# Six of fourteen down products as three rounded passes, with the sums kept channel by token

## What was changed

The sums of the down products are now kept channel by token: the weights are the stationary side and the 512 tokens of the chunk the moving side. Eight chunks use one float32 matmul each. Six chunks (places 1, 3, 5, 7, 9, 11 in the order) use three float32r passes: ScalarE rounds the gated chunk into `gh`, and VectorE or GpSimd (three chunks each) writes the rest into `gl`. After the last chunk of a block ScalarE copies the bank to `yx`, PE transposes it in four parts, and ScalarE copies it again. The down weights of the six chunks are split once, in the fill. The recurrence state `hs` and `wc_sb` have 128 rows, of which the 96 added ones are zero. The residual `xres` holds 12 blocks in a ring, so the loads of the last four wait for stores. The lists of all engines are reordered; of the lists the first part of PE's steady step is shown.

```diff
+XR = 12
+SPLIT = (1, 3, 5, 7, 9, 11)
+LOW_DVE = (1, 5, 9)
+LOW_POOL = (3, 7, 11)
+NSP = len(SPLIT)
...
-        xres = sb("xres", [P, NB * TB])
+        xres = sb("xres", [P, XR * TB])
...
-        wc_sb = sb("wc_sb", [NS, D])
+        wc_sb = sb("wc_sb", [P, D])
...
-        wd_sb = sb("wd_sb", [P, NJ, D])
+        wd_sb = sb("wd_sb", [P, NJ - NSP, D])
+        wd_hi, wd_lo = sb("wd_hi", [P, NSP * D], F32R), sb("wd_lo", [P, NSP * D], F32R)
...
+        def own(b):
+            return xres[:, b % XR * TB:(b % XR + 1) * TB]
...
-        lam, bu, hs = sb("lam", [NS, TB]), sb("bu", [NS, TB]), sb("hs", [NS, 2, TB])
+        c_zero = sem("c_zero")
+        lam, bu, hs = sb("lam", [NS, TB]), sb("bu", [NS, TB]), sb("hs", [P, 2, TB])
...
+        place = {j: n for n, j in enumerate([ORDER[k] for k in SPLIT] + [ORDER[k] for k in range(NJ) if k not in SPLIT])}
+        gh, gl = sb("gh", [P, TB], F32R), sb("gl", [P, TB], F32R)
+        x_hi, x_lov, x_lop = sem("x_hi"), sem("x_lov"), sem("x_lop")
+        x_yt, x_t = sem("x_yt"), sem("x_t")
+
+        def x_gated(eng, b, k):
+            j = ORDER[k]
+            if j < JE:
+                after(eng, x_gc, JE * b + j + 1)
+            else:
+                after(eng, x_gu, NJ * b + k + 1)
+
+        def x_parted(eng, b, k):
+            if k in LOW_DVE:
+                after(eng, x_lov, len(LOW_DVE) * b + LOW_DVE.index(k) + 1)
+            else:
+                after(eng, x_lop, len(LOW_POOL) * b + LOW_POOL.index(k) + 1)
+
+        def x_freed(eng, b, k):
+            s = SPLIT.index(k)
+            after(eng, x_d, NJ * b + SPLIT[s - 1] + 1 if s else NJ * (b - 1) + SPLIT[-1] + 1)
+
+        def x_hi_act(act, b, k):
+            m = rows(ORDER[k])
+            x_gated(act, b, k)
+            x_freed(act, b, k)
+            act.activation(gh[0:m, :], gc[0:m, k % 3, :], ACT.Copy).then_inc(x_hi, 1)
+
+        def x_low(eng, b, k, done):
+            m = rows(ORDER[k])
+            after(eng, x_hi, NSP * b + SPLIT.index(k) + 1)
+            x_freed(eng, b, k)
+            eng.tensor_tensor(gl[0:m, :], gc[0:m, k % 3, :], gh[0:m, :].bitcast(F32), ALU.subtract).then_inc(done, 1)
...
         def x_down_pe(pe, b, k):
             j = ORDER[k]
+            m, w = rows(j), place[j]
             if b == 0 and k == 0:
                 after(pe, l_down, 16)
-            if j < JE:
-                after(pe, x_gc, JE * b + j + 1)
-            else:
-                after(pe, x_gu, NJ * b + k + 1)
             if k == 0:
                 bank_pe(pe, 4)
-            m = rows(j)
-            src = gc[0:m, k % 3, :]
+            if k in SPLIT:
+                if b == 0:
+                    after(pe, s_wsplit, 6)
+                x_parted(pe, b, k)
+                c = slice(w * D, (w + 1) * D)
+                pe.matmul(banks[4][:, :], wd_lo[0:m, c], gh[0:m, :], start=False, stop=True, skip_group_check=True)
+                pe.matmul(banks[4][:, :], wd_hi[0:m, c], gl[0:m, :], start=False, stop=True, skip_group_check=True)
+                pe.matmul(banks[4][:, :], wd_hi[0:m, c], gh[0:m, :], start=False, stop=True,
+                          skip_group_check=True).then_inc(x_d, 1)
+            else:
+                x_gated(pe, b, k)
+                pe.matmul(banks[4][:, :], wd_sb[0:m, w - NSP, :], gc[0:m, k % 3, :],
+                          start=(k == 0), stop=True, skip_group_check=True).then_inc(x_d, 1)
+            emptied[4] = ((x_yt, b + 1),)
+
+        def x_turn_pe(pe, b):
+            after(pe, x_yt, b + 1)
+            bank_pe(pe, 4)
             for i in range(TPB):
-                ins = pe.matmul(banks[4][:, i * P:(i + 1) * P], src[:, i * P:(i + 1) * P], wd_sb[0:m, j, :],
-                                start=(k == 0 and i == 0), stop=True, skip_group_check=True)
-            ins.then_inc(x_d, 1)
+                ins = pe.transpose(banks[4][:, i * P:(i + 1) * P], yx[:, i * P:(i + 1) * P], ident)
+            ins.then_inc(x_t, 1)
...
+        def split_down_act(act):
+            act.wait_ge(l_split, 16)
+            act.activation(wd_hi[:, :], wstage[:, 0:NSP * D], ACT.Copy).then_inc(s_wsplit, 1)
+
+        def split_down_pool(pool):
+            pool.wait_ge(s_wsplit, 5)
+            pool.tensor_tensor(wd_lo[:, :], wstage[:, 0:NSP * D], wd_hi[:, :].bitcast(F32), ALU.subtract).then_inc(s_wsplit, 1)
+
+        def x_yt_act(act, b):
             act.wait_ge(x_d, NJ * (b + 1))
             after(act, X.tmp, b)
+            after(act, X.ybn, b)
+            act.activation(yx[:, :], banks[4][:, :], ACT.Copy).then_inc(x_yt, 1)
+
+        def x_y_act(act, b):
+            act.wait_ge(x_t, b + 1)
             act.activation(yx[:, :], banks[4][:, :], ACT.Copy).then_inc(x_y, 1)
...
         def load_x(sp, b, done):
-            sp.dma_start(blk(xres, b), blk(x, b)).then_inc(done, 16)
+            if b >= XR:
+                sp.wait_ge(s_out, 16 * (b - XR + 1))
+            sp.dma_start(own(b), blk(x, b)).then_inc(done, 16)
...
-                sp.dma_start(blk(out, b), blk(xres, b)).then_inc(s_out, 16)
+                if b > 0:
+                    sp.wait_ge(s_out, 16 * b)
+                sp.dma_start(blk(out, b), own(b)).then_inc(s_out, 16)
...
+            pool.memset(hs[:, :, :], 0.0).then_inc(c_zero, 1)
...
             def steady(i):
+                if has(i - 1):
+                    x_down_pe(pe, i - 1, 10)
+                if has(i + 4):
+                    a_query_pe(pe, i + 4)
                 if has(i + 5):
                     a_state_pe(pe, i + 5)
-                if has(i + 4):
-                    a_query_pe(pe, i + 4)
+                if has(i):
+                    x_hidden_pe(pe, i, 0)
+                if has(i - 1):
+                    x_down_pe(pe, i - 1, 11)
+                    x_down_pe(pe, i - 1, 12)
                 if has(i + 5) and (i + 5) % 2:
                     a_turn_pe(pe, i + 5)
+                if has(i):
+                    r_weights_pe(pe, i)
+                if has(i - 1):
+                    x_down_pe(pe, i - 1, 13)
                 if has(i + 2):
                     c_front_pe(pe, i + 2)
-                if has(i):
-                    x_hidden_pe(pe, i, 0)
-                    r_weights_pe(pe, i)
-                if has(i - 1):
-                    x_down_pe(pe, i - 1, 12)
-                    x_down_pe(pe, i - 1, 13)
                 if has(i + 4):
                     a_outputs_pe(pe, i + 4)
                 if has(i + 2):
                     c_in_pe(pe, i + 2)
+                if has(i):
+                    x_hidden_pe(pe, i, 1)
+                if has(i - 1):
+                    x_turn_pe(pe, i - 1)
+                if has(i):
+                    x_hidden_pe(pe, i, 2)
+                    x_down_pe(pe, i, 0)
+                if has(i + 4):
+                    a_out_pe(pe, i + 4)
+                if has(i):
+                    x_hidden_pe(pe, i, 3)
+                if has(i + 6):
+                    a_front_pe(pe, i + 6)
                 if has(i + 3):
                     b_key_pe(pe, i + 3)
                 if has(i):
-                    x_hidden_pe(pe, i, 1)
...
```

More of the change, by code:

```diff
@@ L1173, in steady @@
                     x_chunk_pool(pool, i, 5)
+                if has(i + 4):
+                    root(pool, Bp.mv, Bp.rs, nb.m, nb.r, nb.n, i + 4)
+                if has(i + 2):
+                    root(pool, C.ymv, C.yrs, nyc.m, nyc.r, nyc.n, i + 2)
+                if has(i):
+                    x_chunk_pool(pool, i, 6)
+                    x_chunk_pool(pool, i, 7)
+                if has(i + 3):
+                    root(pool, Bp.ymv, Bp.yrs, nyb.m, nyb.r, nyb.n, i + 3, 4 * LN_EPS)
+                if has(i):
+                    x_lo_pool(pool, i, 7)
+                    x_chunk_pool(pool, i, 8)
+                    x_chunk_pool(pool, i, 9)
+                    x_chunk_pool(pool, i, 10)
+                if has(i + 3):
+                    add_residual(pool, Bp, i + 3, tmpb)
+                if has(i):
+                    x_chunk_pool(pool, i, 11)
+                if has(i + 2):
+                    add_residual(pool, C, i + 2, tmpc)
+                if has(i + 3):
+                    root(pool, C.mv, C.rs, ncx.m, ncx.r, ncx.n, i + 3)
+                if has(i):
+                    x_lo_pool(pool, i, 11)
+                    x_chunk_pool(pool, i, 12)
+                    x_chunk_pool(pool, i, 13)
+                if has(i + 2):
+                    root(pool, R.mv, R.rs, nr.m, nr.r, nr.n, i + 2)
                 if has(i + 7):
@@ new lines, in fill @@
+                b_shift_act(act, 3)
+                a_query_act(act, 4)
+                x_chunk_act(act, 0, 0)
+                r_weights_act(act, 0)
+                c_front_act(act, 2)
+                x_chunk_act(act, 0, 1)
+                normalise_act(act, A, na, 6, xna)
+                x_hi_act(act, 0, 1)
+                x_chunk_act(act, 0, 2)
+                a_y_act(act, 4)
+                x_chunk_act(act, 0, 3)
+                a_xt_act(act, 6)
```

(117 more changed lines are left out.)

779 lines of the change are left out of this document (371 added, 408 removed).

## The program it belongs to

```python
# third sublayer: recurrence with 32 states
lam = jax.nn.sigmoid(jnp.einsum('btd,nd->btn', u, Wl) + bl)
Bu = jnp.einsum('btd,nd->btn', u, Wb)
def step(h, inp):
    lam_t, bu_t = inp
    h = lam_t * h + bu_t
    return (h, h)
y = jnp.einsum('btn,dn->btd', H, Wc) + u * Dp
# fourth sublayer: 8 experts of width 176 (top 2 weigh in), and a shared MLP of width 352
g = jax.nn.silu(jnp.einsum('td,edf->etf', x, w_gate)) * jnp.einsum('td,edf->etf', x, w_up)
expert_out = jnp.einsum('etf,efd->etd', g, w_down)
y = jnp.einsum('te,etd->td', combine, expert_out).astype(x.dtype)
return y + _swiglu_mlp(identity, sw_gate, sw_up, sw_down)
```

## The kernel as it stood

| what | value |
|---|---|
| device time, median of 3 | 904.15 us (902.96 to 904.67) |
| the profiled execution: its time, its span | 899.18 us, 897.3 us |
| busy share of the span: PE, VectorE, ScalarE, GpSimd | 94%, 68%, 66%, 62% |
| chain that ended last: share of PE | 87% |
| PE idle, 0 to 100 us and 100 to 200 us | 36.3 us, 11.9 us |
| one steady block: from one key product of the mix (L610) to the next | 406.46 us to 457.87 us |
| ScalarE, one 128x512 operation out of a bank (L946) | 596 ns |
| VectorE, one 128x512 product (L961) | 685 ns |
| GpSimd, one 128x512 product (L973) | 1285 ns |
| recurrence output, four products over 32 rows (L719): start; start of the next product | 415.73 us; 416.81 us |
| last down products: start; ScalarE copy of the bank; end of the span | 884.01 us; 887.78 us; 897.3 us |

### One profiled run, no edit

The page is one execution under the profiler, slowest core; times in us unless marked ns, Lnnn a source line. Parts: engine busy times, 40 slices in busy tenths (PEclk is TensorE's granted clock), DMA queues, the critical chain, the costliest instruction groups (busy, mean ns, idle before and its releaser), DMA issues.

```text
span 897.3 us, 20225 instructions
## 1 busy us (share of the span) xinstructions
PE 839.0 (94%) x7172; PEld 672.6 (75%) x7172; DVE 608.4 (68%) x1983; ACT 591.6 (66%) x1243; POOL 558.7 (62%) x777
## 2 busy tenths in 40 slices
PE   4766678999999999999999999999999999999995
PEld 3434446878878787887878787887878788888885
DVE  3376887778686868868686877858585958555342
ACT  3558778666776776777776776677676756646432
POOL 2226664856758395756849385675839495755654
PEclk9999998999999999999999999999999999999998
DMA  5131000000000000001000000000000000000000
GB/s 178 60 106 49 24 16 22 13 25 13 14 25 26 25 20 18 24 14 36 13 25 25 25 13 14 24 14 12 26 12 2 13 13 1 1 14 1 13 13 24
DMA packets 12741, 22.57 MB, mean 25 GB/s; under 512 B 2624, under 2 KB 3552, under 8 KB 12640
## 3 DMA queue, kind: packets, MB, share of 16 engines
q1 hardware_dynamic: 12640, 21.27, 7.0%
HBM read 8.68 MB, written 4.19 MB: 14 GB/s over the span
## 4 chain that ended last, share of the span: by engine, by line
PE 87%; ACT 3%; DVE 3%; POOL 3%; issue 2%; DMA 1%; POOLq 0%; SPq 0%; ACTq 0%; DVEq 0%
PE bank L929 23%; PE bank L906 6%; PE bank L913 6%; PE bank L907 6%; PE bank L908 6%; PE bank L912 6%; PE bank L911 6%; PE bank L231 3%; PE bank L314 3%; PE bank L339 2%; PE bank L381 2%; PE bank L394 2%; PE bank L719 2%; PE bank L342 2%; PE bank L384 2%
## 5 line engine op out<-in xcount | busy, mean ns | idle before, releaser
L973 POOL TENSOR_TENSOR wstage<-gu,cw 128x512 f32<-128x512 f32 x176 | 224.6, 1285 | 52.7 <-DVE gu L961 33.4
L946 ACT ACTIVATE sil<-bank 128x512 f32<-128x512 f32 (+1 forms) x224 | 133.4, 596 | 162.5 <-PE bank L908 141.7
L961 DVE TENSOR_TENSOR gu<-bank,sil 128x512 f32<-128x512 f32 x176 | 119.8, 685 | 165.6 <-PE bank L913 76.7
L929 PE MATMUL bank<-wd_sb,wstage 128*128 128x128 f32 (+1 forms) x1792 | 228.0, 276 | 0.2 <-POOL wstage L973 0.2
L929 PEld LDWEIGHTS bank<-wd_sb,wstage 128*128 128x128 f32 (+1 forms) x1792 | 217.0, 191 | 10.4 <-issue 2.6
L906 PE MATMUL bank<-xh,wg_lo 128*128 128x512 f32 (+1 forms) x224 | 109.1, 487 | 0.3 <-DVE wstage L961 0.3
L913 PE MATMUL bank<-xh,wu_hi 128*128 128x512 f32 (+1 forms) x224 | 88.6, 396 | 0.0
L908 PE MATMUL bank<-xh,wg_hi 128*128 128x512 f32 (+1 forms) x224 | 88.5, 395 | 0.0
L911 PE MATMUL bank<-xh,wu_lo 128*128 128x512 f32 (+1 forms) x224 | 88.4, 395 | 0.0
L907 PE MATMUL bank<-xl,wg_hi 128*128 128x512 f32 (+1 forms) x224 | 88.4, 395 | 0.0
L912 PE MATMUL bank<-xl,wu_hi 128*128 128x512 f32 (+1 forms) x224 | 88.3, 394 | 0.0
(11 more groups left out here) (190 smaller groups left out, 1890.9 us busy)
## 6 DMA issues: line engine op xcount, KB each, us to landing
xres<-x SPq DMA_DIRECT2D x16, 256.0 KB, 2.9
swapped<-k_lin SPq DMA_DIRECT2D x32, 128.0 KB, 2.0
swapped<-q_lin SPq DMA_DIRECT2D x32, 128.0 KB, 2.0
out<-xres SPq DMA_DIRECT2D x16, 256.0 KB, 2.0
cst<-consts SPq DMA_DIRECT2D x2, 512.0 KB, 5.9
wd_sb<-wd SPq DMA_DIRECT2D x1, 896.0 KB, 6.9
wstage<-wg SPq DMA_DIRECT2D x1, 880.0 KB, 5.3
wstage<-wu SPq DMA_DIRECT2D x1, 880.0 KB, 6.5
```

The source lines that it names most:

```text
L929: ins = pe.matmul(banks[4][:, i * P:(i + 1) * P], src[:, i * P:(i + 1) * P], wd_sb[0:m, j, :], start=(k == 0 and i == 0), stop=True, skip_ ...
L946: act.activation(sil[0:m, k % 2, :], banks[gate_bank(k)][0:m, :], ACT.Silu).then_inc(x_sil, 1)
L961: dve.tensor_tensor(dst, banks[up_bank(k)][0:m, :], sil[0:m, k % 2, :], ALU.mult).then_inc(x_gu, 1)
L973: pool.tensor_tensor(gc[:, k % 3, :], gu[:, j % 2, :], cw[:, par, :], ALU.mult).then_inc(x_gc, 1)
```

## Measured

The edit cost 0.59% of the run time.

| | before | changed |
|---|---|---|
| median of 20 runs | 900.52 us (897.23 to 904.70) | 906.53 us (903.51 to 909.12) |
| ratio | 1 | 1.0059, 95% interval 1.0046 to 1.0072 |
| the profiled execution: its time, its span | 899.18 us, 897.3 us | 907.63 us, 905.8 us |

The change makes the kernel slower by 0.6%. The page of the changed kernel: the span, the busy time of the engines, the chain that ended last, and the groups that the change made (name, shapes and count, then busy us, mean ns of one, and the idle time ahead of them with what ended it).

What follows compares the result with a forecast made beforehand. PE was taken to bound the kernel: about 20 us saved over sixteen blocks, less 3 us of new waits and about 1.5 us at the end, with the fill even, gave about -16 us: 888 us, range 876 to 902.

Steps and rivals of the forecast that it cites:

- What PE saves per block in the steady stretch: Steady blocks: PE's work falls by 1.3 us a block, counted sixteen times, about 20 us.
- six split chunks: Down products: three float32r passes take 0.70 us in place of 0.90, saving 0.20 us per chunk, 1.2 us a block.
- eight wide ones: Down products: one float32 matmul of 512 columns takes 0.86 us, 0.04 us less, saving 0.3 us on eight chunks.
- the recurrence output: PE's recurrence output over 128 rows: 0.9 us in place of 1.08, saving 0.2 us a block.
- the turn: Four transposes on PE that the change adds to each block, costing 0.43 us.
- PE's waits, allowed at 0.2 us a block: Steady blocks: side engines reach about 80% and PE still bounds; new waits cost 0.2 us a block, 3 us.
- The rounded passes as the source of the gain: Down products of six chunks: three float32r passes save 1.2 us a block on PE.
- The fill, taken as even: Reordered fill, where PE idles 48 us in the first 200: no net change, with several us of doubt.
- The drain, counted at the steady saving of 1.3 us a block and 1.5 us for the longer end: End of the kernel: the same saving per block as elsewhere, and about 1.5 us more for a copy and four transposes.
- The way to the slower side that was named: Copy and subtraction, 9.6 us a block, stall PE; a quarter exposed gives 922 us; chance of slower 0.10.

## Afterwards

### Why the prediction was wrong

The change was forecast to save 16 us, and it cost 6.0 us by the medians (906.53 against 900.52 us, a ratio of 1.0059). Step by step:

- **What PE saves per block in the steady stretch.** Forecast: 1.3 us, from 0.2 us on each of six split chunks, 0.04 on each of eight wide ones and 0.2 on the recurrence output, less 0.43 for the turn. Measured: 1.27 us (PE work of two blocks 102.60 us before, 100.07 after). The parts were less exact: a split chunk takes 0.77 us, not 0.70, where it took 0.92 before, because its first pass mostly follows a float32 product and pays for the switch; the wide ones save 0.07 us each; other products fell by 0.3 us a block and the gate and up products rose by 0.2, which the forecast had not counted. That the sum came out to 0.03 us is in part luck.
- **PE's waits, allowed at 0.2 us a block. This step failed first.** The forecast held that side engines at 80% leave PE the bound. In the trace PE's waits are 1.02 us a block, and 6.6 us from block 10 to the end in place of 0.5. In blocks 1 to 9, 7.7 of the 9.2 us are for the rest of a split chunk that GpSimd computes, and from block 10 on 3.1 of 6.6. With GpSimd's three subtractions left out, and all passes of PE kept, the kernel took 892.59 us, by the ratios 12.6 us less than the changed one and 0.8% less than before. So the saving was there, and GpSimd's part took it back. The forecast had compared averages. But half of GpSimd's idle time lies in one stretch of 5.15 us, and it is then busy without a gap over 0.3 us for 34 us, in which two of the three rests are due. Moving the subtraction that PE waits for ahead of four small operations took that wait away and brought another: GpSimd's later items slipped back, one of them ran beside a subtraction of VectorE, which took 1.80 us in place of 1.27, and PE waited 0.68 us for VectorE. The period stayed at 51.02 us and the time rose to 909.81 us. Whether GpSimd's load or the longer chain of each split chunk weighs more, no run separates.
- **The rounded passes as the source of the gain.** Forecast: they bring 1.2 of the 1.3 us. With all fourteen chunks as one wide float32 matmul and no rounding, the kernel took 902.87 us, by the ratios 2.2 us less than with the split, which is hardly clear of noise. On PE alone the split saves 0.90 us a block against that form, and its waits cost 1.02.
- **The fill, taken as even. This step failed too, and it is as large as the whole loss.** The kernel before, with nothing changed but the order of the lists in the fill, took 906.79 us, a ratio of 1.0056 with an interval of 1.0030 to 1.0082. The changed kernel's ratio is 1.0059. In the trace of the kernel before with the new fill, as in the changed kernel's, PE idles more in the first 200 us and works at a lower granted clock (a mean of 0.67 in the changed kernel and 0.74 in this one from 140 to 160 us, where before it was 0.93). What this order costs inside the changed kernel isn't shown by itself: with the fill of the changed kernel put back in the old order it took 911.05 us, and block 0 took 56.5 us in place of 48.1. The forecast had seen that PE idles 48 us there and that every list was reordered, and gave it no sum, only some doubt. The Trainium skill, page "TensorE: Matmul & The Clock Gate", section "Why this matters for your kernels", advises against long idle gaps between bursts of matmuls since the clock falls after them. The traces agree in part: the fill with more idle time has the lower clock, but its longest gap behind the first product isn't longer (3.22 us, against 3.44 before), and from 143 to 154 us its clock was near the lower level (a mean of 0.53) after no gap over 1.3 us in the 9 us before.
- **The drain, counted at the steady saving of 1.3 us a block and 1.5 us for the longer end.** From block 10 to the end PE's work fell by only 2.0 us (229.98 to 227.94) and its idle time rose by 6.0, so that this part got 3.8 us longer. Without GpSimd's three subtractions this part took 239.1 us, and with no chunk rounded or subtracted at all 242.4 us, so the split makes at least part of the loss. My reading, which no run isolates beyond that: the chain from gate product to down product has less other work to hide behind there, and the change made it one rounding and one subtraction longer.
- **The way to the slower side that was named** (the longer chain stalls PE) did take place in the steady blocks, at a tenth of its full price of 9.6 us a block. Without the fill, the rest of the change would have left the time about even (-2.5 us in blocks 1 to 9 and +3.8 us after, in the traces).

The cause of the outcome, then: a saving of 1.27 us a block on PE that GpSimd's subtractions mostly cancel in the steady steps and turn into a loss in the drain (12.6 us in all), and a new order of the fill that costs 5 us when it is put alone into the kernel before. Without the first the ratio is 0.9919, with the new fill order still in it; with the second alone it is 1.0056. A kernel with neither was not run.

### What to carry to other kernels

When the engine that sets the time waits for others in list order, an average load of 80% doesn't show that there is room: look at the stretch in which the new item is due and find how long the engine that computes it has been busy without a gap there. In a full stretch, expect part of the item on the path: here three items of 1.29 us, two of them in the full stretch, cost 0.92 us a block in the steady steps and more in the drain. A reordering is a change by itself, with its own price; time it alone, best by putting only the new order into the old kernel. And before paying for a second form of a product with work on three engines, measure the plain form in the new layout: here it did no worse than the split (902.87 against 906.53 us).

### What the runs showed of the hardware

- A float32 matmul of 512 columns costs 0.86 us and a float32r pass 0.23 us, a ratio of 3.7. The Trainium skill, page "FP8 and Floating Point Precision", section "TensorE Precision Notes", gives float32 as four passes; the trace's 3.7 is near that. A float32r product behind a float32 one costs 0.08 us more (from the first pass of a split chunk to the second 0.31 us at 427.58 us, from the second to the third 0.23 us).
- Four products over 32 rows took 1.08 us, and over 128 rows, with 96 of them zero, 0.89 us. The Trainium skill, page "TensorE: Matmul & The Clock Gate", section "Why this matters for your kernels", says that a single product over 32 rows takes as long as one over 128; in this kernel the group of four took longer, and the measurement decides. No run shows whether the 0.19 us lie in the products or where they meet products over 128 rows.
- A subtraction of VectorE grew by the whole time that it ran beside an addition of GpSimd (both 128x512, from two tiles of SBUF): it took 0.96, 1.27 and 1.80 us with 0.41, 0.72 and 1.25 us of overlap (without GpSimd's rests, changed kernel, rest of chunk 7 moved), which is the overlap plus 0.55 us each time. So what GpSimd takes on can also lengthen VectorE's work.
- The first two small operations (128x4) of a normalisation take 0.23 us each on GpSimd at most places, but 0.56 and 0.63 us at 438.16 and 438.69 us in the changed kernel, while VectorE ran 128x512 products. No run isolates the reason for these.
- With stalls of up to 4.7 us in each block in the kernel with all rests on VectorE, the granted clock fell in the steady stretch too (0.93 to 0.97 in each 100 us from 200 to 700 us, where the changed kernel had 1.00), and PE's work in blocks 1 to 9 took 474 us in place of 450.
